# Tile 0's dense pass from edge bits kept on chip, and two pairs of PSUM banks in turn for the projection

**Profile.** One profiled execution on the slowest core, in us unless ns is written; L12 is line 12 of the kernel. 1 busy time (PEld: TensorE's weight loads), 2 busy tenths in 40 slices (PEclk: granted clock), 3 DMA queues, 4 the chain that ended last, 5 costly groups with the idle time before them and its releaser, 6 DMA issues.

```text
span 852.3 us, 10622 instructions
## 1 busy us (share of the span) xinstructions
PE 602.2 (71%) x2585; PEld 384.6 (45%) x2628; DVE 612.7 (72%) x2382; ACT 578.0 (68%) x531; POOL 603.0 (71%) x689
## 2 busy tenths in 40 slices
PE   6598887466967668787786746688668685776761
PEld 5466663333645335453553424445345352443430
DVE  4247563287689767778897679678877867888784
ACT  3034546388788777887787678768877886797710
POOL 4487425778778776777774777778878786878762
PEclk9799998799889897896988979799998997988875
DMA  8999997999999999999999999999999998999611
GB/s 323 401 406 399 375 390 302 416 403 416 412 416 417 415 418 415 416 419 397 382 376 425 413 373 420 409 348 374 408 419 413 415 415 338 399 412 411 252 26 44
DMA packets 62849, 320.20 MB, mean 376 GB/s; under 512 B 19286, under 2 KB 37943, under 8 KB 46400
## 3 DMA queue, kind: packets, MB, share of 16 engines
q1 hardware_dynamic: 36176, 285.49, 82.2%
q0 software_dynamic: 25456, 29.79, 10.5%
q10 hardware_dynamic: 1152, 4.19, 1.3%
HBM read 344.79 MB, written 17.14 MB: 425 GB/s over the span
## 4 chain that ended last, share of the span: by engine, by line
DMA 27%; DVE 21%; issue 21%; PE 15%; POOL 12%; ACT 2%; POOLq 0%; SPq 0%; ACTq 0%; DVEq 0%
POOL GATH L1499 10%; DMA ADJ<-in_adj_dram 9%; DMA GATH<-haug,ids 8%; PE acc L515 6%; DMA WORK<-in_adj_dram,smalls 5%; PE pk L529 4%; DMA X<-in_x_dram 3%; PE acc L540 2%; DVE diag L835 2%; DMA out_dram<-Y 2%; DVE GATH L762 2%; ACT WORK L1317 2%; DVE PART L845 2%; DVE smalls L776 1%; DVE Y L863 1%
## 5 line engine op out<-in xcount | busy, mean ns | idle before, releaser
L1317 ACT ACTIVATE WORK<-ADJ 128x4096 bf16<-128x4096 int32 x128 | 462.1, 3611 | 156.1 <-PE pk L529 79.4
L1499 POOL DMA_INDIRECT GATH<-haug,ids x448 | 468.7, 1046 | 133.2 <-issue 129.2
L529 PE MATMUL pk<-WORK,D 128*128 128x512 bf16 x981 | 267.9, 423 | 146.8 <-ACT WORK L1317 143.6
L529 PEld LDWEIGHTS pk<-WORK,D 128*128 128x128 bf16 x1024 | 101.0, 105 | 288.6 <-ACT WORK L1317 171.9
L540 PE MATMUL acc<-GATH,diag 128*128 128x256 f32 x512 | 149.2, 443 | 56.0 <-DVE diag L835 56.0
L540 PEld LDWEIGHTS acc<-GATH,diag 128*128 128x128 f32 x512 | 114.9, 229 | 96.5 <-DVE diag L835 71.0
L515 PE MATMUL acc<-Waug,GATH 128*128 128x258 f32 x256 | 66.2, 403 | 11.9 <-DVE GATH L762 11.8
L771 DVE MAX8 smalls<-pk 128x8 f32<-128x512 f32 x64 | 44.5, 695 | 32.1 <-issue 32.1
L845 DVE SCALAR_TENSOR_TENSOR PART<-GATH,smalls,PART 128x256 f32<-128x256 f32 x128 | 62.2, 486 | 4.5
L515 PEld LDWEIGHTS acc<-Waug,GATH 128*128 128x128 f32 x256 | 48.9, 198 | 24.7 <-issue 16.8
L606 PE MATMUL mid_acc<-X,WORK 128*128 128x256 f32 x256 | 59.0, 384 | 0.0
(11 more groups left out here) (165 smaller groups left out, 762.2 us busy)
## 6 DMA issues: line engine op xcount, KB each, us to landing
ADJ<-in_adj_dram SPq DMA_DIRECT2D x128, 2048.0 KB
haug<-GATH POOLq DMA_DIRECT2D x32, 258.0 KB, 8.6
out_dram<-Y SPq DMA_DIRECT2D x32, 256.0 KB, 11.7
GATH<-haug,ids POOLq DMA_INDIRECT x448
X<-in_x_dram SPq DMA_DIRECT2D x1, 4096.0 KB, 32.5
WORK<-in_adj_dram ACTq DMA_DIRECT2D x8, 512.0 KB, 10.9
X<-in_x_dram SPq DMA_DIRECT2D x1, 3072.0 KB, 27.1
X<-in_x_dram SPq DMA_DIRECT2D x1, 1024.0 KB, 6.4
```

The source lines that it names most:

```text
L529: done = nc.tensor.matmul(pk[s % PKS][:], D16[:, k, :], A16[:, q % 2, k * BW:(k + 1) * BW], start=(half == 0 and k == 0), stop=(half == 1 ...
L1317: act.activation(A16[:, q % 2, :], ADJ[:, q % 4, :], ACT.Relu, scale=HALF_SCALE if q % 2 else 1.0, accum_out=degree[:, q // 2, q % 2:q % 2 ...
L1499: pool.indirect_dma_start(out=GATH[:, r, k * DA:(k + 1) * DA], out_offset=None, in_=haug, in_offset=bass.IndirectOffsetOnAxis(ap=ids[:, t ...
```

**Old kernel.**

| | before |
|---|---|
| time, median of 3 runs (lowest to highest) | 853.82 us (851.44 to 854.61) |
| the profiled execution: its own time, its span | 854.12 us, 852.3 us |
| busy share of the span: PE, DVE, ACT, POOL | 71%, 72%, 68%, 71% |
| DMA moved | 320.20 MB, mean 376 GB/s |
| DMA rate in the 40 slices, typical | 400 to 420 GB/s; 302 in the seventh (128 to 149 us), 26 and 44 in the last two |
| chain that ended last: DMA, DVE, issue, PE, POOL | 27%, 21%, 21%, 15%, 12% |

**Reference program.**

```python
def gnn(adjacency, features, W, attn):          # 8192x8192 int32, 8192x256, 256x256, 512x1
    h = features @ W
    s1, s2 = h @ attn[:256, 0], h @ attn[256:, 0]
    e = leaky_relu(s1[:, None] + s2[None, :], 0.2)
    e = where(adjacency > 0, e, -9e15)
    return elu(softmax(e, axis=1) @ h)
out = layernorm(x + gnn(adj, x, W, attn))        # over the 256 features
```

**Modification.** Tile 0's two halves are now turned into bf16 and counted by VectorE (`mark_first`), as marks of 0 or 1; ScalarE only scales them. The packed numbers of tile 0 are turned into 16-bit words and kept (`keep_bits`), and in place of the eight loads of 512 KB (`mid_load`), VectorE takes two blocks of 512 columns of bits out of these words for each chunk (`mid_unpack`). The eight chunks of round 0 start two steps earlier. The projection writes to two pairs of PSUM banks in turn, the second pair made of the banks that `list_ps` and `mid_acc` have later.

```diff
+        first_bits = mid_rows[:, D + P:D + P + BW // 2].bitcast(U32)
+        first_words = mid_slope_z[:, 0:BW].bitcast(U32)
...
-        mid_acc = ps("mid_acc", [P, D])
-        list_ps = ps("list_ps", [P, 4 * P])
+        spare = ps("spare", [P, 2, 512])
+        list_ps = spare[:, 0, :]
+        mid_acc = spare[:, 1, 0:D]
+        proj = [acc, spare]
...
-            return 7 + 3 * x if x < MC else 34 + 3 * (x - MC)
+            return 5 + 3 * x if x < MC else 34 + 3 * (x - MC)
...
             def project(g):
                 pe.wait_ge(xT_copied, g + 1)
-                if g >= 1:
-                    pe.wait_ge(h_copied, 2 * g)
+                if g >= 2:
+                    pe.wait_ge(h_copied, 2 * (g - 1))
...
-                        done = nc.tensor.matmul(acc[:, u, 0:DA], XT[g % 2][:, at:at + P], Waug[:, c, :],
+                        done = nc.tensor.matmul(proj[g % 2][:, u, 0:DA], XT[g % 2][:, at:at + P], Waug[:, c, :],
...
             def pack(q):
...
+                if q == 2 * PKS:
+                    pe.wait_ge(bits_steps, 1)
...
             def copy_h(g):
-                dve.tensor_copy(S12[:, GROUP * g:GROUP * (g + 1), :], acc[:, :, D:DA]).then_inc(h_copied, 1)
-                dve.tensor_copy(HB[g % HBS], acc[:, :, 0:DA]).then_inc(h_copied, 1)
+                dve.tensor_copy(S12[:, GROUP * g:GROUP * (g + 1), :], proj[g % 2][:, :, D:DA]).then_inc(h_copied, 1)
+                dve.tensor_copy(HB[g % HBS], proj[g % 2][:, :, 0:DA]).then_inc(h_copied, 1)
...
             def scan_max(s):
...
+                if s == 0:
+                    keep_bits()
+
+            def mark_first(q):
+                dve.wait_ge(adj_loaded[q], 16)
+                dve.tensor_scalar(A16[:, q, :], ADJ[:, q, :], 0.0, 0.0, ALU.is_gt, ALU.add,
+                                  accum_out=degree[:, 0, q:q + 1]).then_inc(first_marked, 1)
+                if q == 1:
+                    dve.wait_ge(first_marked, 2)
+                    dve.tensor_scalar(degree[:, 0, 1:2], degree[:, 0, 1:2], HALF_SCALE, None, ALU.mult)\
+                        .then_inc(first_degree, 1)
+
+            def keep_bits():
+                dve.tensor_scalar(first_words, pk[0][:], 2.0 ** (BLOCKS - 1), None, ALU.mult).then_inc(bits_steps, 1)
+                dve.wait_ge(bits_steps, 1)
+                dve.tensor_scalar(first_bits, first_words[:, BW // 2:], BLOCKS, None, ALU.logical_shift_left)\
+                    .then_inc(bits_steps, 1)
+                dve.wait_ge(bits_steps, 2)
+                dve.tensor_tensor(first_bits, first_bits, first_words[:, 0:BW // 2], ALU.bitwise_or)\
+                    .then_inc(bits_steps, 1)
+
+            def mid_unpack(x):
+                dve.wait_ge(bits_steps, 3)
+                for k in range(2):
+                    for part in range(2):
+                        at = k * BW + part * BW // 2
+                        shift = BLOCKS - 1 - (2 * x + k) + part * BLOCKS
+                        dve.tensor_scalar(mid_adj[:, at:at + BW // 2].bitcast(U32), first_bits, shift, 1,
+                                          ALU.logical_shift_right, ALU.bitwise_and).then_inc(mid_unpacked, 1)
...
             for g in range(G):
                 copy_h(g)
                 if g + 2 < G:
                     copy_xT(g + 2)
+                if g in (2, 4):
+                    mark_first(g // 2 - 1)
...
             def mid_pieces(s):
...
                 for x in chunk_at(s - 2):
                     mid_logits(x)
+                for x in chunk_at(s):
+                    if x < MC:
+                        mid_unpack(x)
...
-            def mid_load(x):
-                if x == 0:
-                    act.wait_ge(rest_zeroed, 5)
+            def mid_penalise(x):
+                if x < MC:
+                    act.wait_ge(mid_unpacked, 4 * (x + 1))
                 else:
-                    act.wait_ge(mid_logged, x)
-                act.dma_start(mid_adj, adj_tiles[:, 0, x * MW:(x + 1) * MW]).then_inc(mid_adj_loaded[0], 16)
-
-            def mid_penalise(x):
-                act.wait_ge(mid_adj_loaded[x // MC], 16 * (x % MC + 1))
+                    act.wait_ge(mid_adj_loaded, 16 * (x % MC + 1))
...
-            for q in range(2 * EARLY):
+            for q in range(2):
+                act.wait_ge(first_marked, q + 1)
+                cols = slice(0, HW if q else 1)
+                act.activation(A16[:, q, cols], A16[:, q, cols], ACT.Copy, scale=HALF_SCALE if q else 1.0)\
+                    .then_inc(counted, 1)
+            for q in range(2, 2 * EARLY):
                 count(q)
```

More of the change, by code:

```diff
@@ L274, in gat_resnorm @@
         mid_consts = sem("mid_consts")
-        mid_adj_loaded = [sem(f"mid_adj_loaded{r}") for r in range(2)]
+        first_degree = sem("first_degree")
+        first_marked = sem("first_marked")
+        bits_steps = sem("bits_steps")
+        mid_unpacked = sem("mid_unpacked")
+        mid_adj_loaded = sem("mid_adj_loaded")
         mid_spread = sem("mid_spread")
@@ L1045, in mid_rank_rows @@
                 dve.wait_ge(mid_rank_steps, 3)
+                dve.wait_ge(first_degree, 1)
                 dve.scalar_tensor_tensor(out=handled[:, 0:1], in0=degree[:, 0:1, 1], scalar=1.0 / HALF_SCALE,
@@ L1387, in mid_pieces @@
                     mid_slope(x)
-                for x in chunk_at(s):
-                    if x < MC:
-                        mid_load(x)
                 for r in round_at(s - 3):
                     mid_elu_exp(r)
-            for q in range(2 * EARLY):
+            for q in range(2):
[4 more added lines that the diff above has]
+            for q in range(2, 2 * EARLY):
                 count(q)
@@ L1559, in mid_gather @@
                     in_offset=bass.IndirectOffsetOnAxis(ap=mid_parts[:, c:c + 1], axis=0),
-                    bounds_check=N * MC - 1, oob_is_err=False).then_inc(mid_adj_loaded[1], 16)
+                    bounds_check=N * MC - 1, oob_is_err=False).then_inc(mid_adj_loaded, 16)
             def mid_inverse_std(r):
@@ L1572, in mid_store @@
                 pool.wait_ge(mid_normed, r + 1)
-                for b in range(2):
-                    pool.wait_ge(out_stored[b], 16 * (MID_TILES // 2 // 2 + 1))
+                if r == 0:
+                    pool.wait_ge(out_stored[0], 16)
+                else:
+                    for b in range(2):
+                        pool.wait_ge(out_stored[b], 16 * (MID_TILES // 2 // 2 + 1))
                 mid_gate()
```

**Effect.** Run time went down by 1.1%.

The changed kernel takes 842.73 us (median of four runs, 841.53 to 843.73) against 853.29 us; the ratio is 0.9885 with a 95% interval of 0.987 to 0.9899, so 8.6 to 11.1 us less. Its profiled execution took 842.70 us, span 841.0 us.

The account below looks back on a forecast made before the run. The prediction took the 16 DMA engines to bound the kernel where the change acts. It summed 853.8 - 10 (load) - 3 (opening) + 3 (VectorE 2, marking 1) = 843.8 us, said 843 us, range 834 to 851 us.

Parts of the forecast that it names:

- The second load is 10 us, all of it on the path as long as VectorE keeps up: Round 0: dropping tile 0's second load of 4.19 MB saves 10 us at 417 GB/s, if VectorE keeps up.
- VectorE has slack: its unpacking costs perhaps 2 us: Round 0: VectorE, idle 41 of 198 us, takes 11 us of unpacking; perhaps 2 us lost to later scans and weights.
- The rival that VectorE bounds round 0: Round 0: unpacking and marking replace the saved transfer; half shown gives about 860 us; slower by over 0.5% had chance 0.07.
- The opening stage gains 3 us, since its DMA engines are full at 395 GB/s: Opening: TensorE need not wait for the copy of h; full DMA leaves at most 5% against 417 GB/s, counted 3 us.
- The 0.3 us per group: Opening: TensorE waits some 0.3 us per group after projection and transposes, up to 10 us over 32 groups.
- The two marking passes cost 1 us, since TensorE has a second pair of banks and x is still landing: Groups 2 and 4: two VectorE passes of about 5 us each, hidden by spare banks and landing x, cost 1 us.

**Why the prediction came out, and which terms were off.**

The forecast was 843 us with a range of 834 to 851 us; the time is 842.73 us. The main cause of the measured 10 us is two savings of about equal size, 6.4 and 6.6 us net of what they cost, and the second is also what lets the first one show. First, tile 0's second load is gone: moving its 4.19 MB again beside the changed kernel, with nothing waiting for them, brought the time back to 853.28 us, 11.2 us more than with the change; kept bits alone, marked by ScalarE, took 845.10 us, 6.4 us under the kernel before. Second, the projection into two pairs of PSUM banks took the kernel before to 846.42 us by itself, 6.6 us less, and it also hides the marking passes that the kept bits need: with those passes on VectorE and one pair of banks the kernel took 852.38 us, with two pairs 842.73 us.

- **"The second load is 10 us, all of it on the path as long as VectorE keeps up."** Right as far as the runs show. Moving the bytes again cost 11.2 us (the two intervals together leave some 2 us either way), and the time was lost while the copies ran. What the kept bits bring by themselves is less: 6.4 us (4.0 to 8.8) with one pair of banks and the marking on ScalarE. The forecast had 10 - 2 = 8 us for that.
- **"VectorE has slack: its unpacking costs perhaps 2 us."** Right in kind and nearly in size. The 32 passes take 0.28 us each by the median, and twice as many cost 2.3 us (not clear of the noise), where all of their time on the path would be 9 us. The rival that VectorE bounds round 0, with some 860 us, did not occur.
- **"The opening stage gains 3 us, since its DMA engines are full at 395 GB/s."** This is the term that was mis-sized: it measured 6.6 us. The step that failed was to read a DMA share of 1.01 as an upper bound on the rate. From 65 to 100 us the share was 1.00 at 384 GB/s before, and 1.01 at 424 GB/s with the two pairs alone. The share says that packets were under way, not that no more would have fitted. ScalarE showed it in the kernel before: from 30 to 130 us it waited 63.5 us for TensorE's packing and had no listed wait for adjacency, so TensorE set the pace there, and not the load; from 172 to 380 us it did wait for adjacency, 24.6 us in 16 waits. The 0.3 us per group that the forecast had counted, up to 10 us in all, was the better bound: from 30 to 130 us TensorE's waits for the copy of h came to 11.0 us in the kernel before. The Trainium skill, page "Perfetto Trace Analysis", section "Identifying the Most-Contended Engine", says to judge DMA by its HBM utilization, the bytes moved per second against a peak, and not by occupancy, because 16 engines make occupancy misleading; by the two rates at one share the trace agrees. The Trainium skill, page "DMA: Bandwidth & Descriptors", section Bandwidth, gives 425 GB/s for one 16 MB load issued from GpSimd. The 424 GB/s measured here, with loads and stores mixed, comes close to that. An estimate by that page's figure instead of 417 GB/s would have left the opening 7%, 7 us.
- **"The two marking passes cost 1 us, since TensorE has a second pair of banks and x is still landing."** Right for the banks: 1.4 us with two pairs, not told from nothing, against 7.0 us with one, where TensorE waited 3.39 us behind the second pass and then took 3.57 us for a group of 1.98 us, at a granted clock of 0.53. Landing x hid nothing: the first pass started at 31.81 us, behind a copy that had waited for x until 31.20 us, and though the last 4 MB of x were still landing, TensorE waited for x no more. The price estimated at 5 us a pass was 4.41 us.

The total came so close partly by luck, because the errors met: the opening gained 6.6 us where 3 were counted, the kept bits 6.4 us where 8 were, and the two together less than their sum of 13.0 us (11.2 us with ScalarE's marks, a difference within the intervals).

What stays open: with the 4.19 MB moved again from HBM to HBM the changed kernel took 853.28 us, 6.9 us over the kernel before with the two pairs alone (846.42 us), though both move the same 320.20 MB. The marking with two pairs (1.4 us) and a like price for the unpacking as for its doubling (2.3 us) would make 3.7 us of that. The rest may be the writes to HBM in place of on-chip memory, or the earlier start of the copies; neither was tried alone. So 11.2 us is the price of these copies, and for the load itself it may be a little high.

**What to carry to other kernels.**

In a kernel that the DMA engines bound, bytes that are moved twice are worth their size divided by the rate, and another engine may do several us of work to save them as long as it has idle time in that stretch and the work doesn't stand in front of a copy on which another engine waits. Test the parts of a change alone and together: the kept bits were worth nothing with one pair of banks and VectorE's marks, and 6.4 us with the marks on an engine that was idle there. A DMA share near 1.00 is not yet a bound; see first whether some engine waits for a transfer in that stretch. Before work is put in front of a copy, count also what the wait does to TensorE's clock: here a wait of 3.39 us made the next group 1.6 us longer.

**What the runs showed of the hardware that was not expected.**

- The DMA share stood at 1.00 to 1.01 from 65 to 100 us at 384 GB/s and at 424 GB/s alike, and at 0.92 with 341 GB/s where bits were kept with one pair of banks and VectorE's marks.
- A copy of 512 KB from HBM to HBM landed in 10.6 us by the median, the load of the same bytes into on-chip memory in 10.9 us, and both took 1.3% of the 16 engines' span; the copy's writes to HBM did not show in the engines' time.
- An int32 to bf16 pass with an added count over 128 x 4096 took 4.41 us on VectorE, 3.6 us on ScalarE; a shift and mask over 128 x 256 uint32 took 0.28 us.
- With one pair of banks and VectorE's marks, TensorE stood still for 3.39 us and its next group ran at a granted clock of 0.53 (1.2 GHz is 0.5), 3.57 us in place of 1.98 us; a group later the clock was 1.00 again.
